# A six-layer graph network on one core: V made behind vlo, residual rows copied by ScalarE, weights loaded in pieces, output indices staged a tile ahead

**Profile.** One profiled execution on the slowest core, in us unless ns is written; L12 is line 12 of the kernel. 1 busy time (PEld: TensorE's weight loads), 2 busy tenths in 40 slices (PEclk: granted clock), 3 DMA queues, 4 the chain that ended last, 5 costly groups with the idle time before them and its releaser, 6 DMA issues.

```text
span 2684.3 us, 49688 instructions
## 1 busy us (share of the span) xinstructions
PE 2312.4 (86%) x11146; PEld 1861.4 (69%) x11147; DVE 1672.9 (62%) x3239; ACT 1160.6 (43%) x2430; POOL 1018.9 (38%) x1216
## 2 busy tenths in 40 slices
PE   1162899898999998878899799999899999899898
PEld 1162677776787776656677578888688888777786
DVE  7882897666898777777666644444444444655454
ACT  3441555444565444667666533333333333212222
POOL 0285765655642210375554320221300310364433
PEclk9956999999999999999999899999999999999999
DMA  7742664433754533999998674644555633697553
GB/s 268 273 165 72 187 182 134 128 106 96 224 169 137 148 102 102 285 308 312 250 244 219 182 223 157 169 122 131 169 175 161 165 111 120 204 271 211 160 164 113
DMA packets 226527, 477.59 MB, mean 178 GB/s; under 512 B 30623, under 2 KB 32279, under 8 KB 221346
## 3 DMA queue, kind: packets, MB, share of 16 engines
q1 hardware_dynamic: 163986, 330.99, 36.6%
q0 software_dynamic: 62480, 145.96, 23.8%
HBM read 308.41 MB, written 168.92 MB: 178 GB/s over the span
## 4 chain that ended last, share of the span: by engine, by line
PE 51%; issue 12%; DMA 11%; DVE 10%; POOL 7%; ACT 4%; POOLq 2%; DVEq 1%; SPq 1%; ACTq 0%
PE bank L1070 14%; PE bank L1072 14%; PE bank L1071 14%; PE bank L1037 5%; POOL ntab L522 3%; PE bank L1063 3%; DMA XR<-h 2%; DMA XR<-in_x,astage 2%; DMA X<-h 2%; DVE V L1788 2%; DVE work L1712 2%; DMA X<-h,gstage 1%; DVE work L1754 1%; ACT xhi L1199 1%; DMA X<-in_x 1%
## 5 line engine op out<-in xcount | busy, mean ns | idle before, releaser
L1070 PE MATMUL bank<-W,xhi 128*128 128x512 f32 x1920 | 809.4, 422 | 11.0 <-DVE xlo L1701 10.9
L1072 PE MATMUL bank<-W,xlo 128*128 128x512 f32 x1920 | 765.2, 399 | 0.0
L1071 PE MATMUL bank<-W,xhi 128*128 128x512 f32 x1920 | 761.9, 397 | 0.0
L1701 DVE TENSOR_TENSOR xlo<-bank,xhi 128x512 fp32r<-128x512 f32 x480 | 330.4, 688 | 455.9 <-ACT xhi L1199 452.8
L1199 ACT CAST xhi<-bank 128x512 fp32r<-128x512 f32 x480 | 281.6, 587 | 767.5 <-PE bank L1037 765.4
L1754 DVE TENSOR_TENSOR work<-bank,bias 128x512 f32<-128x512 f32 x480 | 330.7, 689 | 263.0 <-PE bank L1072 255.8
L677 POOL DMA_INDIRECT G<-h,stage_i x192 | 194.2, 1012 | 731.7 <-DVE V L1788 687.9
L1070 PEld LDWEIGHTS bank<-W,xhi 128*128 128x128 f32 x1920 | 369.2, 192 | 86.0 <-DVE xlo L1701 14.5
L1072 PEld LDWEIGHTS bank<-W,xlo 128*128 128x128 f32 x1920 | 367.2, 191 | 85.4
L1037 PE MATMUL bank<-ident,X 128*128 128x128 f32 x1920 | 295.1, 277 | 148.4 <-DMA X<-h,gstage 60.0
L1071 PEld LDWEIGHTS bank<-W,xhi 128*128 128x128 f32 x1920 | 369.5, 192 | 63.0
(11 more groups left out here) (247 smaller groups left out, 2809.6 us busy)
## 6 DMA issues: line engine op xcount, KB each, us to landing
h<-OUT SPq DMA_DIRECT2D x400, 256.0 KB, 3.4
X<-h SPq DMA_DIRECT2D x400, 256.0 KB, 4.1
XR<-h SPq DMA_DIRECT2D x80, 256.0 KB, 5.8
x<-Y SPq DMA_DIRECT2D x80, 256.0 KB, 6.1
XR<-x SPq DMA_DIRECT2D x80, 256.0 KB, 3.7
X<-in_x SPq DMA_DIRECT2D x10, 1024.0 KB
XR<-in_x SPq DMA_DIRECT2D x10, 1024.0 KB, 6.9
h<-G SPq DMA_DIRECT2D x10, 1024.0 KB, 4.8
```

The costliest lines, as they stand in the source:

```text
L1070: mm(h, hi[:, c, :], W[:, w, c, :], start=first and c == 0, stop=False, skip_group_check=True)
L1071: mm(h, hi[:, c, :], W[:, w + 1, c, :], start=False, stop=False, skip_group_check=True)
L1072: last = mm(h, lo[:, c, :], W[:, w, c, :], start=False, stop=final and c == KC - 1, skip_group_check=True)
L1701: v.tensor_tensor(xlo[:, j % 2, :, :].rearrange("p c k -> p (c k)"), psT[j % 2][:, :], xhi[:, j % 2, :, :].bitcast(F32).rearrange("p c k - ...
```

**Starting point.**

| what | value |
|---|---|
| time, median of 3 | 2686.18 us (2686.17 to 2687.26) |
| the profiled execution's own time | 2686.09 us |
| its span in the profile | 2684.3 us |
| busy: PE, DVE, ACT, POOL | 2312.4, 1672.9, 1160.6, 1018.9 us |
| DMA moved over the span | 477.59 MB, mean 178 GB/s |
| moved per second, from 1200 to 1300 us (third layer) | 300 GB/s |
| PE's wait for V in layer 0 (290 to 690 us) | 12.7 us in 9 waits |
| PE's wait for a load of X at the start of layers 1, 3, 4 | 4.2, 3.7, 3.3 us |

**Computes.**

```python
# x: 10000 x 512 float32; 15000 edges (src, dst), one self loop per node; every weight 512 x 512
h = relu(layernorm(x))
for i in range(3):                       # layers 0, 1, 2 ("third layer" is l = 2)
    x_in = h
    agg = segment_sum(h[src], dst) * inv_cnt
    y = agg @ W_l[i].T + h @ W_r[i].T + b[i]
    h = relu(layernorm(y) * ln_g[i] + ln_b[i]) + x_in
x = x + h                                # x1 in the kernel, made in the third layer
h = relu(layernorm(x))
for i in range(3):                       # layers 3, 4, 5
    neigh = segment_sum(h[src], dst) * inv_deg
    h = h @ Ws_self[i] + neigh @ Ws_neigh[i] + bs[i]
    if i != 2: h = relu(h)
return x + h
```

**Modification.** VectorE makes V of the next tile directly behind vlo of this one, and no longer at the end of the tile. In the third layer ScalarE copies XR from the X tile, as it does in layers 0 and 1, and the loads of XR from memory on the SP queue are gone. The 2 MB of weights of the next layer are loaded in eight pieces of 256 KB, one ahead of each tile's load in quads 1 and 2, instead of in two of 1 MB ahead of the loop. In the last layer the index column of the next tile's scatter is copied behind the scatter of this one, and the number of the quad before comes from a small table.

```diff
 def load_weights(l, part=None):
-    sp.dma_start(wraw[:, 0, :, :], wa.rearrange("(c p) n -> p c n", p=P)).then_inc(wraw_loaded, 16)
-    sp.dma_start(wraw[:, 1, :, :], wb.rearrange("(c p) n -> p c n", p=P)).then_inc(wraw_loaded, 16)
+    for m, w in ((0, wa), (1, wb)):
+        for c in range(KC):
+            if part in (None, KC * m + c):
+                sp.dma_start(wraw[:, m, c, :], w[c * P:(c + 1) * P, :]).then_inc(wraw_loaded, 16)
...
 # SP: load_tile
-if (l - 1 if isinstance(q, int) and q == 0 else l) < LA - 1:
+if (l - 1 if isinstance(q, int) and q == 0 else l) < LA:
     wait_alone(sp, xr_ready, n + 1)
 else:
     wait_alone(sp, xhi_ready, n + 1 - QUAD)
...
 # SP, the loop of a layer (load_input and its calls are gone)
 if l < L - 1:
     sp.wait_ge(w_low, 8 * (l + 1))
-    load_weights(l + 1)
-with sp.Fori(1, NQ - 1) as q:
+def quad(q, part=None):
     for j in range(QUAD):
+        if part is not None:
+            load_weights(l + 1, part + j)
         if l:
             load_tile(l, q + 1, j)
-        if l == LA - 1:
-            load_input_lagged(q + 1, j)
...
+if l < L - 1:
+    for q in (1, 2):
+        quad(q, QUAD * (q - 1))
+with sp.Fori(3 if l < L - 1 else 1, NQ - 1) as q:
+    quad(q)
...
 # GpSimd: gather_x_again
-wait_alone(pool, xr_loaded[j], 16 * q + 16)
+wait_alone(pool, xr_ready, (LA - 1) * NT + n + 1 + XR_CREDIT)
...
 # GpSimd: scatter_out
-nc.gpsimd.tensor_copy(astage[:, j:j + 1], pos_node_i[:, ds(n, 1)]).then_inc(fin_staged, 1)
 wait_alone(pool, fin_staged, n + 1 + QUAD)
 pool.indirect_dma_start(out=out, ... astage[:, QUAD + j:QUAD + j + 1] ...)
+... wait for the scatter that last used slot j + 1 ...
+stage_out(n + 1, (j + 1) % QUAD)
...
 # ScalarE: split
 nc.scalar.copy(xhi[...], psT[j % 2][:, :]).then_inc(xhi_ready, 1)
-if l < LA - 1:
-    act.wait_ge(out_ready, n + 1)
+if l < LA:
+    if l < LA - 1:
+        act.wait_ge(out_ready, n + 1)
+    else:
+        act.wait_ge(out_ready, l * NT + j + 1)
+        act.wait_ge(x1_ready, QUAD * q + j + 1)
     nc.scalar.copy(XR[:, j, :], X[:, j, :, :]...).then_inc(xr_ready, 1)
...
 # VectorE: a heavy tile
     lagged(l, q, j, *bias_first)
     split_v(l, h, j)
+    complete_next(l, q, h, j)
     if l < LA:
         lagged(l, q, j, (2, scale), (2, shift_up))
     split_next(l, q, j, True)
     if l < LA:
         lagged(l, q, j, *end_of(l))
-if h is not None:
-    if j < QUAD - 1:
-        complete(l, q, h, j + 1)
-    else:
-        with dve.If(q < NQ - 1):
-            complete(l, within(q + 1, 1, NQ - 1), h + 1, 0)
```

More of the change, by code:

```diff
@@ L127, in build_gnn @@
         scal_f = sb("scal_f", [1, 16], F32)
+        prev_i = sb("prev_i", [1, NQ], I32)
         small_i = sb("small_i", [1, 4], I32)
@@ L249, in build_gnn @@
         x_staged = sem("x_staged")
-        xr_loaded = [sem(f"xr_loaded{j}") for j in range(QUAD)]
         y_staged = sem("y_staged")
@@ L372, in _, with load_weights @@
                 load_rows(b, QUAD * P * b)
-            def load_weights(l):
+            def load_weights(l, part=None):
                 wa, wb = (W_l[l], W_r[l]) if l < LA else (Ws_neigh[l - LA], Ws_self[l - LA])
-                sp.dma_start(wraw[:, 0, :, :], wa.rearrange("(c p) n -> p c n", p=P)).then_inc(wraw_loaded, 16)
-                sp.dma_start(wraw[:, 1, :, :], wb.rearrange("(c p) n -> p c n", p=P)).then_inc(wraw_loaded, 16)
+                for m, w in ((0, wa), (1, wb)):
+                    for c in range(KC):
+                        if part in (None, KC * m + c):
+                            sp.dma_start(wraw[:, m, c, :], w[c * P:(c + 1) * P, :]).then_inc(wraw_loaded, 16)
             sp.wait_ge(next_built, 1)
@@ L426, in store_tile @@
                 sp.dma_start(H[l + 1][ds((QUAD * q + j) * P, P), :], OUT[:, j, :]).then_inc(out_stored[j], 16)
[L428 to L436, removed]
-                else:
-                    load_input(quad_before(q), QUAD + j - 2)
             def store_x1(q, j):
@@ L449, in _ @@
             for l in range(L):
-                if l == LA - 1:
-                    sp.wait_ge(out_ready, l * NT + OUT_CREDIT)
-                    for j in range(2):
-                        load_input(0, j)
                 for j in range(QUAD):
@@ L456, in _ @@
                         load_tile(l, 1, j)
-                    if l == LA - 1:
-                        load_input(*((1, j - 2) if j >= 2 else (0, j + 2)))
                     if l == L - 1:
@@ L477, in _ @@
                         elif j < QUAD - 1:
-                            store(l, within(q - 1, 0, NQ - 3), j + 1)
+                            store(l, q - 1 if isinstance(q, int) else within(q - 1, 0, NQ - 3), j + 1)
                         else:
                             store(l, q, 0)
-                if l == LA - 1:
-                    for j in (QUAD - 2, QUAD - 1):
-                        load_input(NQ - 1, j)
+                if l < L - 1:
[3 more added lines that the diff above has]
+                    quad(q)
                 if l < L - 1:
@@ L746, in quad @@
                 def quad(q, first=None, then=None, later=True):
+                    if l == L - 1:
+                        p = before(q, 1 if later else 0)
                     for j in range(QUAD):
@@ L754, in quad @@
                         else:
-                            scatter_out(quad_before(q), j)
+                            scatter_out(p, j, later)
                         if then:
@@ L761, in plain @@
                         with pool.If(q > 0):
-                            quad(q)
+                            quad(q, later=False)
                     else:
@@ L858, in _, with stage_out, scatter_out @@
             pool.sem_inc(fin_staged, QUAD)
-            def scatter_out(q, j):
+            def stage_out(n, j):
+                nc.gpsimd.tensor_copy(astage[:, QUAD + j:QUAD + j + 1], pos_node_i[:, ds(n, 1)]).then_inc(fin_staged, 1)
+            def scatter_out(q, j, later):
                 n = QUAD * q + j
@@ L864, in scatter_out, with before @@
                 wait_alone(pool, out_ready, (L - 1) * NT + n + 1 + OUT_CREDIT)
-                nc.gpsimd.tensor_copy(astage[:, j:j + 1], pos_node_i[:, ds(n, 1)]).then_inc(fin_staged, 1)
                 wait_alone(pool, fin_staged, n + 1 + QUAD)
                 pool.indirect_dma_start(
-                    out=out, out_offset=bass.IndirectOffsetOnAxis(ap=astage[:, j:j + 1], axis=0),
+                    out=out, out_offset=bass.IndirectOffsetOnAxis(ap=astage[:, QUAD + j:QUAD + j + 1], axis=0),
                     in_=OUT[:, j, :], in_offset=None, bounds_check=N - 1, oob_is_err=False).then_inc(fin_stored[j], 16)
+                if j == QUAD - 1:
+                    wait_alone(pool, fin_stored[0], 16 * q + 16)
+                elif later:
+                    wait_alone(pool, fin_stored[j + 1], 16 * q)
+                else:
+                    with pool.If(q > 0):
+                        wait_alone(pool, fin_stored[j + 1], 16 * q)
+                stage_out(n + 1, (j + 1) % QUAD)
+            def before(q, least):
+                return pool.value_load(prev_i[0:1, ds(q, 1)], min_val=least, max_val=NQ - 2)
             def other_work(l, q, j):
@@ L876, in other_work @@
                 if l == L - 1:
[L877 to L881, removed]
+                    with pool.If(q > 0):
+                        scatter_out(before(q, 0), j, False)
             def heavy_steps(l):
@@ L945, in _ @@
                     stage_again(0, 0)
+                if l == L - 1:
+                    stage_out(0, 0)
                 if l in (0, LA - 1, L - 1):
@@ L957, in _ @@
                     for j in range(QUAD):
-                        scatter_out(NQ - 1, j)
+                        scatter_out(NQ - 1, j, True)
             for j in range(QUAD):
@@ L1512, in _ @@
             link(v.tensor_tensor(rt[0:1, 5, :], rt[0:1, 2, :], rt[0:1, 4, :], ALU.subtract))
+            v.tensor_scalar(prev_i[0:1, :], iota[0:1, 0:NQ], -1.0, 0.0, ALU.add, ALU.max)
             v.tensor_copy(rnd_i[0:1, 0, 0:NQ], rt[0:1, 5, :])
@@ L1521, in weights @@
             def weights(l):
-                dve.wait_ge(wraw_loaded, 32 * (l + 1))
+                dve.wait_ge(wraw_loaded, 32 * KC * (l + 1))
                 v.tensor_tensor(wraw[:, 1, :, :].rearrange("p c n -> p (c n)"),
@@ L1808, in lagged, with complete_next @@
                 run_late()
+            def complete_next(l, q, h, j):
+                if j < QUAD - 1:
+                    complete(l, q, h, j + 1)
+                else:
+                    with dve.If(q < NQ - 1):
+                        complete(l, within(q + 1, 1, NQ - 1), h + 1, 0)
             def split_v(l, h, j):
```

**Predicted.** It took saturated DMA engines to bound the third layer's light tiles and TensorE, pausing for V, the heavy tiles. Terms 25 + 33 + 12 = 70 us off 2686.2 gave 2616 us, range 2588 to 2652.

**After the run.** Faster: a run takes 2.9% less time than it did.

The changed kernel takes 2610.77 us (median of 4 runs, 2607.17 to 2613.71) against 2686.18 us; the ratio is 0.9713 with a 95% interval of 0.9700 to 0.9725, so 75 us or 2.9% are gone. The profiled execution took 2612.05 us, its span is 2610.0 us.

The account below looks back on a forecast made before the run.

Parts of the forecast that it names:

- V no longer stands behind the split of the next X and the residual: TensorE's waits for V, first three layers: 33 of 46 us expected to go with V made earlier.
- The 12 us of waits put down to layer 1: TensorE's waits for V in the second layer, about 12 us, counted within the 46 us.
- the last three layers were said to hold hardly any: TensorE's waits for V in the last three layers: hardly any, so no gain was counted there.
- The third layer's light tiles: Removing 80 loads of 256 KB takes 0.53 us off each of 48 light tiles, 25 us.
- equal limits near 3.9: Third layer's light tiles: DMA falls to 3.9 us per tile, ScalarE with its added copy equals it; 4.2 with waits.
- starting rate: Third layer's light tiles before the change: 38 tiles in 180 us, 4.73 us per tile, DMA engines saturated.
- removing one of six transfers: Third layer's light tiles: one of six 256 KB transfers goes, so DMA takes 4.73 us x 5/6, 3.9 us.
- The weights in pieces: Layer starts: X loads pass between the weight pieces, so 12 of 18 us of waits go.
- The output indices: Last layer: early output indices are off the path, worth 0 to 2 us.
- The strongest way to the other side: VectorE stalls on gathers, ScalarE's copy delays xhi; 0.3 us lost per heavy tile, ending near 2705 us; chance slower 0.03.

**Why the prediction was right, and where it was not.**

**The measured outcome and its main cause.** The kernel went from 2686.18 to 2610.77 us. The largest cause is that V of the next tile is made directly behind vlo: made early in the kernel before, with nothing else changed, it gives 2643.69 us (ratio 0.9833, 45 us), and with V alone put back late the changed kernel takes 2663.57 us (51 us more). The other parts, each put back alone, are worth 25 us (residual rows by ScalarE), 17 us (weights in pieces) and 7 us (output indices). The forecast of 2616 us, 2588 to 2652, held. Layers are counted from 0 here, so the third layer is layer 2, and of the 80 tiles of a layer 0 to 47 are light and 48 to 79 heavy.

**V no longer stands behind the split of the next X and the residual.** This was the mechanism forecast, and it held. VectorE runs its program in order, and V had stood behind an operation that can only start when TensorE has turned the next X and ScalarE has copied it. TensorE then waited for V before each of its turns. The Trainium skill, page "PSUM — Partial Sum Buffer", section "Engine vs sequencer instructions", says that the queues of ScalarE, VectorE and GpSimd are strictly first in, first out; the trace agrees, with 31 waits in the 32 heavy tiles of layer 1 before and one after. The term was 33 us; put back, V costs 7.9, 7.7 and 19.8 us in the heavy tiles of layers 0, 1 and 2, 35 us. But two steps under it were wrong. The 12 us of waits put down to layer 1 were read from a stretch of layer 2 (1340 to 1540 us), and so counted twice; layer 1's pause stood in the weight-load rows instead, 17.6 us in 31 waits. That 33 came out close to 35 all the same is luck. And the last three layers were said to hold hardly any. In layers 3 and 4 the heavy tiles took 199.3 and 199.2 us with V early alone against 200.8 before, 3 us together, which the comparison of before and after (200.8 and 201.0) hides, since the shift of addresses below took them back. With V late the last layer took 11 us more in its heavy tiles, about half of it with a lower clock (0.98 against 1.00 granted), but the early V alone showed no gain there. What V is worth in the last layer stays open.

**The third layer's light tiles.** Forecast was 25 us: from 4.73 us per tile down to 4.2, with ScalarE and the DMA engines equal limits near 3.9. The 48 light tiles went from 229.2 to 209.9 us, 19 us, and with the loads of residual rows alone put back they take 17.5 us more. The term was too large because its starting rate was. The 4.73 us came from 1120 to 1300 us, of which the last 17 us are heavy tiles with TensorE's longest wait for V, 6.4 us. Light tiles 8 to 47 took 180.2 us before and 167.0 after, or 4.5 and 4.2 us per tile; the 0.23 us in the starting rate are 11 of the 25 us. (The rest of the 19 us are 6 in the first eight tiles, where the smaller weight pieces help as well.) So the forecast rate of 4.2 was met, but not by the working behind it. ScalarE is no limit: with its copy cut from 512 to 8 columns the kernel took 2611.51 us, the same. And the DMA engines did not get near 3.9: removing one of six transfers was taken as one sixth of their time, but a megabyte of the plain loads costs 2.7 us of the engines and one of the indirect gathers 5.4, so the loads that went were of the cheap kind, and six of the new weight pieces fall into the same tiles. The engines' time fell by 9% where 17% were counted. The heavy tiles, for which the sum had no term from the residual rows, gained 5.5 us by them, so that the part as a whole came out at the forecast's 25 us. That is luck.

**The weights in pieces.** Forecast 12 of 18 us of waits, measured 17: with the two 1 MB transfers back the first 8 tiles of layers 1 to 4 took 5.3, 8.4, 6.5 and 5.5 us more. The mechanism was right, the term too small. With whole transfers TensorE waits for X there for 4.7, 9.0, 5.6 and 4.3 us, 23.6 in all, and with the pieces for 0.4, so nearly all of this wait went and not two thirds. A part comes back in the tiles behind: tiles 8 to 47 of layer 2 take 167.0 us with the pieces and 163.7 without.

**The output indices.** Forecast 0 to 2 us, since GpSimd was held to be off the path. Put back late they cost 7 us, ratio 0.9740 against 0.9713, with intervals that just touch. GpSimd is little busy, but its scatter's landing frees the output buffer. In tiles 8 to 47 of the last layer VectorE waited 19.7 us for that before, nothing after, and 18.8 us with the indices alone late, and these tiles took 135.4, 130.6 and 136.3 us. This step was wrong.

**What no term had: 80 bytes.** The parts sum to 100 us, the change gave 77. The new index table is allocated ahead of the X, xhi, xlo, vhi and vlo tiles and moves them by 80 bytes; with that shift one group of products takes 394 ns on average and without it 389. An unused tile of 80 bytes at the same place makes the kernel before 0.58% slower, 2698.49 us, 16 us. Taken as the shift's price, that is the largest part of the missing 23 us; with the 45 us that V gives at the old addresses, 45 + 25 + 17 + 7 - 16 = 78 comes close to the 77 measured, closer than the 6 to 8 us to which each term is good can promise. But that the price is the same in the changed kernel is not shown: there, moving the table behind the others gives 2600.48 us on another chip, ratio 0.9702, 3 us from 0.9713 and not told apart from it. Its heavy tiles are 1.5 to 1.8 us shorter in layers 1, 3 and 4 and 2.8 us longer in layer 2. The shift explains all of the lost gain in the heavy tiles of layers 3 and 4, and 1.3 to 1.4 of the 3.2 and 3.5 us that tiles 8 to 47 lost there; of the rest, 1.2 and 1.8 us are TensorE's waits for X, of which there are none in these tiles with the whole transfers. The Trainium skill, page "SBUF — State Buffer", section "Operand start alignment", asks that an operand start at a multiple of its element size, 4 bytes for fp32, as a rule of legality; 80 bytes keep that rule and still cost 16 us here.

**The strongest way to the other side** was VectorE stalling on gathered rows. VectorE does stand idle ahead of V now, 24 us in the heavy tiles of layer 2 against 5 before, but it costs TensorE little: its waits for xlo, which such stalls would lengthen, are 3.2 us in layer 2 after and were 6.2 before.

The range held because errors went both ways: put back one at a time, V, weights and indices were worth 18, 5 and 6 us more than their terms (51, 17 and 7 against 33, 12 and about 1), and the parts together gave 23 us less than their sum, 16 of which is the size of the shift.

**What to carry to other kernels.**

In an engine that runs in order, put the operation that the bottleneck waits for directly behind the last one that it truly needs, and look for its waits in the weight-load rows too: pauses of half a microsecond showed there and not in the matmuls' row. Take a rate per tile from a stretch that holds tiles of one kind alone; 17 us of another kind in 180 raised the rate from 4.5 to 4.73 us, which over 48 tiles is 11 us too much. Price a removed transfer by its own queue's engine time per megabyte, not by its share of bytes. When a new tile is added, even a tiny one, time the shift of the tiles behind it by itself, or allocate it behind the operands of the matmuls, so that nothing moves.

**What the runs showed that was not expected.**

- An unused allocation of 80 bytes ahead of TensorE's operands makes the kernel 0.58% slower (2698.49 against 2682.77 us, interval 0.40 to 0.76%), with the mean of one group of 128x512 products at 394 ns against 389. Which of the moved tiles does it was not tried.
- In a stretch where the DMA engines are saturated (share 1.05 to 1.07), GpSimd's indirect transfers, most of them adding gathers, took 5.4 to 5.6 us of all 16 engines per megabyte, SP's plain ones 2.7 to 2.8.
- ScalarE busy for 147 of 164 us was no limit: a cut to 132 of 161 us left the kernel's time as it was.
